# Query projections of two attentions: plain float products become three passes over halves

## The diff under test

Both query projections become three passes over halves. In the first attention ScalarE makes the high halves of W_Q and of the transposed tokens, and VectorE the low halves; they lie in memory that other tiles use later, among it the staging buffer, so that the splitting of later weights waits for the queries. The transposes go in two pairs with a unit of values between them. In the second attention W_Q comes already split from DRAM (GpSimd splits it during the first attention: 28 tiles instead of 24), so that its load is 2 MB and no longer 1 MB; the tokens are split as in the first. Its quarters of work done ahead before the queries' scores go from 3, 2, 1 to 3, 2, 4, 1, the total over the kernel being the same.

```diff
-    LATER, LATER_SLOTS = 3, 8
+    LATER, LATER_SLOTS = 3, 10
...
         if G == 0:
+            sp.wait_ge(self.q_ps, self.N_CH)
             self.load_later(sp, 0)
...
# first attention, TensorE
-                for u in range(nv // 2 - 1):
-                    project_v0(u)
+                project_v0(0)
                 pe.wait_ge(x_in, 32)
                 pe.wait_ge(self.k_done, nk)
-                transpose_tokens(pe, core, ZT, z, z_done, zT_ps, zT_done)
-                project_v0(nv // 2 - 1)
-
-                pe.wait_ge(w_in_q, 16)
+                transpose_tokens(pe, core, ZT, z, z_done, zT_ps, zT_done, tiles=range(2))
+                project_v0(1)
+                transpose_tokens(pe, core, ZT, z, z_done, zT_ps, zT_done, tiles=range(2, NT))
+                for u in range(2, nv // 2):
+                    project_v0(u)
+
                 pe.wait_ge(zT_done, NT)
                 for ch in range(n_ch):
...
-                        last = pe.matmul(core.bank[QB[ch % 2]][:, :], wq[:, c, ch * P:(ch + 1) * P], zT[:, c, :],
-                                         start=(c == 0), stop=(c == NC - 1))
+                        if ch == 0:
+                            pe.wait_ge(wq_lo_done, c + 1)
+                        last = three_passes(pe, core.bank[QB[ch % 2]][:, :], (wq_hi[c][:, n], wq_lo[:, c, n]),
+                                            (zT_hi[:, c, :], zT_lo[:, c, :]), c == 0, c == NC - 1)
...
# first attention, ScalarE
+                def split_wq_hi(c):
+                    act.wait_ge(w_in_q, 16)
+                    act.activation(wq_hi[c], wq[:, c, :], ACT.Copy).then_inc(wq_hi_done, 1)
...
+                for c in range(2):
+                    split_wq_hi(c)
+                self.copy_v(act, V0[0], 0, 0)
+                split_zT_hi(0)
+                split_zT_hi(1)
+                split_wq_hi(2)
+                self.copy_v(act, V0[1], 0, 1)
+                split_zT_hi(2)
+                split_zT_hi(3)
+                split_wq_hi(3)
+                for u in range(2, nv // 2):
                     self.copy_v(act, V0[u % 2], 0, u)
...
# first attention, VectorE
+                def split_wq_lo(c):
+                    dve.wait_ge(wq_hi_done, c + 1)
+                    dve.tensor_tensor(wq_lo[:, c, :], wq[:, c, :], wq_hi[c].bitcast(F32),
+                                      ALU.subtract).then_inc(wq_lo_done, 1)
+
+                def split_zT_lo(t):
+                    dve.wait_ge(zT_hi_done, t + 1)
...
+                split_wq_lo(0)
+                split_wq_lo(1)
+
+                dve.wait_ge(self.lo_done, 2 * NC)
+                split_zT_lo(0)
+                split_zT_lo(1)
+                split_wq_lo(2)
+                split_zT_lo(2)
+                split_zT_lo(3)
+                split_wq_lo(3)
...
# second attention
-            EARLY = (3, 2, 1)
+            EARLY = (3, 2, 4, 1)
...
-                sp.dma_start(wq[:, :, :], self.w_q.rearrange("(c p) n -> p c n", p=P)).then_inc(w_in_q, 16)
+                sp.dma_start(wq[:, :, :, :].bitcast(F32), self.w_q.rearrange("c p h n -> p c h n")).then_inc(w_in_q, 16)
...
                 ahead.tensor(pe, ("xa1 early", 0), EARLY[0])
-                transpose_tokens(pe, core, ZT, z, z_done, zT_ps, zT_done)
-                ahead.tensor(pe, ("xa1 early", 1), EARLY[1])
+                for i in range(2):
+                    transpose_tokens(pe, core, ZT, z, z_done, zT_ps, zT_done, tiles=range(2 * i, 2 * i + 2))
+                    ahead.tensor(pe, ("xa1 early", 1 + i), EARLY[1 + i])
...
-                        last = pe.matmul(core.bank[QB[ch % 2]][:, :], wq[:, c, ch * P:(ch + 1) * P], zT[:, c, :],
-                                         start=(c == 0), stop=(c == NC - 1))
+                        n = slice(ch * P, (ch + 1) * P)
+                        last = three_passes(pe, core.bank[QB[ch % 2]][:, :], (wq[:, c, 0, n], wq[:, c, 1, n]),
+                                            (zT_hi[:, c, :], zT_lo[:, c, :]), c == 0, c == NC - 1)
...
-                ahead.tensor(pe, ("xa1 early", 2), EARLY[2])
+                ahead.tensor(pe, ("xa1 early", 3), EARLY[3])
```

More of the change, by code:

```diff
@@ L213, in scalar, with transpose_tokens @@
         act.activation(self.sd[:, :], self.mv[:, :, 1], ACT.Sqrt, bias=eps).then_inc(self.std, 1)
-def transpose_tokens(pe, core, banks, src, src_ready, ps_ready, copied, base=0):
-    for t in range(NT):
+def transpose_tokens(pe, core, banks, src, src_ready, ps_ready, copied, base=0, tiles=range(NT)):
+    for t in tiles:
         pe.wait_ge(src_ready, base + t + 1)
@@ L281, in __init__ @@
         self.w_hi, self.w_lo = sb("w_hi", [P, NC, 1024], F32R), sb("w_lo", [P, NC, 1024], F32R)
+        with nc.sbuf_tensor("ahead_q_hi", [P, 2, 1024], F32R) as self.q_hi:
+            pass
         self.staging = sb("staging", [P, self.SLOTS, 512])
@@ L371, in __init__ @@
         self.later += tiles.sources
-        assert len(self.later) == self.LATER * self.LATER_SLOTS
+        assert len(self.later) <= self.LATER * self.LATER_SLOTS and len(self.later) % 2 == 0
         self.v_units = [(kc, h) for kc in range(4) for h in range(2)]
@@ L421, in sync_for_later @@
         if G < self.LATER_SLOTS:
-            for j in range(self.LATER * G, self.LATER * (G + 1)):
+            for j in range(self.LATER * G, min(self.LATER * (G + 1), len(self.later))):
                 self.spill_later(sp, j)
@@ L498, in run @@
             self.k = sb("k", [P, n_ch, KEYS])
+            with nc.sbuf_tensor("xa0_v0_first", [P, 2, 1024], F32), \
+                    nc.sbuf_tensor("xa0_zT_lo", [P, NC, TOK], F32R) as zT_lo:
+                pass
             self.v = [sb("v0", [P, 4, 1024])]
+            with nc.sbuf_tensor("xa0_wq_lo", [P, NC, 1024], F32R) as wq_lo:
+                pass
             self.v.append(sb("v1", [P, 4, 1024]))
@@ L502, in run @@
             wv_raw = self.v[0]
+            with nc.sbuf_tensor("xa0_zT_hi", [P, NC, TOK], F32R) as zT_hi:
+                pass
             prob = sb("prob", [P, 2 * per_ch, 512])
+            with nc.sbuf_tensor("xa0_wq_hi2", [P, 1024], F32R) as wq_hi2:
+                pass
             probT = sb("probT", [P, per_ch, 512])
@@ L509, in run @@
             wk_raw = q_all[:, :, :].rearrange("p a b -> p (a b)").rearrange("p (c n) -> p c n", c=NC)
-            z, zT = q_all, prob[:, 0:4, :]
+            z = q_all
             wo_hi, wo_lo = [w[:, :, :].rearrange("p a b -> p (a b)").rearrange("p (c n) -> p c n", c=n_ch)
@@ L527, in run @@
             wo_in = semaphores(core, "xa0", "wo_in0 wo_in1")
-            (x_in, wo_hi_done, wo_lo_done, o_hi_done, o_lo_done, w_in_q, mask_in, bias_done, z_done, zT_ps, zT_done,
-             q_ps, q_done, s_ps, s_done, e_done, r_done, p_done, pT_ps, pT_done, o_ps, o_done, y_ps,
+            (x_in, wo_hi_done, wo_lo_done, o_hi_done, o_lo_done, w_in_q, wq_hi_done, wq_lo_done, mask_in, bias_done,
+             z_done, zT_ps, zT_hi_done, zT_done, self.q_ps, q_done, s_ps, s_done, e_done, r_done, p_done, pT_ps, pT_done, o_ps, o_done, y_ps,
              y_done) = semaphores(core, "xa0", """
-             x_in wo_hi wo_lo out_hi out_lo wq_in mask_in bias_done z_done zT_ps zT_done
+             x_in wo_hi wo_lo out_hi out_lo wq_in wq_hi wq_lo mask_in bias_done z_done zT_ps zT_hi zT_done
              q_ps q_done scores_ps masked exp_done inv_done prob_done probT_ps probT_done out_ps out_done y_ps
              y_done""")
+            q_ps = self.q_ps
+            with nc.sbuf_tensor("xa0_wq_hi3", [P, 1024], F32R) as wq_hi3:
+                pass
             tern.open(ctx)
+            wq_hi = [ahead.q_hi[:, 0, :], ahead.q_hi[:, 1, :], wq_hi2[:, :], wq_hi3[:, :]]
             norm, next_norm = Norm(core, ctx, "xa0_ln", z_done), NextNorm(core, "xa0")
@@ L764, in _, with split_zT_hi @@
                 act.wait_ge(self.lo_done, 2 * NC)
-                for u in range(nv // 2 - 1):
-                    self.copy_v(act, V0[u % 2], 0, u)
[L767 to L772, removed]
+                def split_wq_hi(c):
+                    act.wait_ge(w_in_q, 16)
+                    act.activation(wq_hi[c], wq[:, c, :], ACT.Copy).then_inc(wq_hi_done, 1)
+                def split_zT_hi(t):
+                    act.wait_ge(zT_ps, t + 1)
+                    act.activation(zT_hi[:, :, t * P:(t + 1) * P],
+                                   core.bank[ZT[t % 2]][:, :].rearrange("p (c n) -> p c n", c=NC),
+                                   ACT.Copy).then_inc(zT_hi_done, 1)
+                for c in range(2):
[9 more added lines that the diff above has]
+                for u in range(2, nv // 2):
+                    self.copy_v(act, V0[u % 2], 0, u)
                 for c in (0, 1):
@@ L870, in _ @@
                 norm.vector(dve, x, z)
+                def split_wq_lo(c):
[4 more added lines that the diff above has]
+                    dve.wait_ge(zT_hi_done, t + 1)
+                    at = slice(t * P, (t + 1) * P)
```

(41 more changed lines are left out.)

## The computation

```python
# layer 0: 16 heads of 64           layer 1: 16 heads of 32
Q = (input_Q @ W_Q)                 # 512 tokens x 512, by 512 x 1024
q = shape(H @ Wq, Lq) * dph ** (-0.5)   # 512 tokens x 512, by 512 x 512
...
scores = jnp.einsum('bhqd,bhkd->bhqk', Q, K) / np.sqrt(D_K)
attn = jax.nn.softmax(scores, axis=-1)
context = jnp.einsum('bhqk,bhkd->bhqd', attn, V)
x = x + context @ W_O
```

## Baseline

| what | value |
|---|---|
| time, median of 3 runs | 1123.19 us (1119.89 to 1123.58) |
| the profiled execution: time, span | 1119.24 us, 1117.4 us |
| granted TensorE clock, mean | 0.997 of full speed |
| TensorE busy | 1083.5 us, 97% |
| TensorE weight loads | 831.8 us, 74% |
| VectorE busy | 538.2 us, 48% |
| ScalarE busy | 468.6 us, 42% |
| GpSimd busy | 246.7 us, 22% |
| DMA | 157.90 MB, mean 141 GB/s |

### Profiler output for the unedited kernel

The page is one execution under the profiler, slowest core; times in us unless marked ns, Lnnn a source line. Parts: engine busy times, 40 slices in busy tenths (PEclk is TensorE's granted clock), DMA queues, the critical chain, the costliest instruction groups (busy, mean ns, idle before and its releaser), DMA issues. The chain is left out here.

```text
span 1117.4 us, 18335 instructions
## 1 busy us (share of the span) xinstructions
PE 1083.5 (97%) x7382; PEld 831.8 (74%) x7382; DVE 538.2 (48%) x1143; ACT 468.6 (42%) x893; POOL 246.7 (22%) x238
## 2 busy tenths in 40 slices
PE   7999999999999999999999999999999999899988
PEld 5657777777777777778977888767657766678867
DVE  5112323222224554354547322676726687748875
ACT  4433333345554333351112222276436677536531
POOL 0003434100000000050452664096002000064400
PEclk9999999999999999999999999999999999999989
DMA  8125565533432433260722231564366553350031
GB/s 311 53 103 213 187 227 202 208 117 113 151 116 80 135 112 119 88 219 17 297 77 84 76 95 38 207 217 155 128 239 235 196 209 115 133 189 1 2 151 38
DMA packets 62741, 157.90 MB, mean 141 GB/s; under 512 B 5824, under 2 KB 15424, under 8 KB 57024
## 3 DMA queue, kind: packets, MB, share of 16 engines
q1 hardware_dynamic: 51424, 127.09, 32.7%
q10 hardware_dynamic: 11232, 29.63, 7.3%
HBM read 109.51 MB, written 47.19 MB: 140 GB/s over the span
## 5 line engine op out<-in xcount | busy, mean ns | idle before, releaser
L234 PE MATMUL bank<-ahead_ctx_hi,ahead_w_hi 128*128 128x512 f32 x384 | 157.4, 410 | 8.3 <-DVE ahead_w_lo L859 7.5
L234 PE MATMUL bank<-ahead_ctx_hi,ahead_w_lo 128*128 128x512 f32 x384 | 150.8, 393 | 0.0
L234 PE MATMUL bank<-ahead_ctx_lo,ahead_w_hi 128*128 128x512 f32 x384 | 150.5, 392 | 0.0
L905 DVE COPY xa_q_all<-bank 128x128 f32<-128x128 f32 x32 | 9.3, 291 | 205.9 <-PE bank L697 205.9
L234 PE MATMUL bank<-xa_wv_hi,ahead_ctx_hi 128*128 128x512 f32 x256 | 99.8, 390 | 0.0
L234 PE MATMUL bank<-xa_wv_lo,ahead_ctx_hi 128*128 128x512 f32 x256 | 99.6, 389 | 0.0
L234 PE MATMUL bank<-xa_wv_hi,ahead_ctx_lo 128*128 128x512 f32 x256 | 99.6, 389 | 0.0
L476 ACT ACTIVATE xa_v<-bank 128x512 f32<-128x512 f32 x64 | 38.2, 598 | 132.4 <-PE bank L234 132.3
L234 PEld LDWEIGHTS bank<-ahead_ctx_hi,ahead_w_hi 128*128 128x128 f32 x384 | 72.7, 189 | 24.9 <-DVE ahead_ctx_lo L453 7.5
L234 PEld LDWEIGHTS bank<-ahead_ctx_hi,ahead_w_lo 128*128 128x128 f32 x384 | 72.5, 189 | 15.7
L234 PEld LDWEIGHTS bank<-ahead_ctx_lo,ahead_w_hi 128*128 128x128 f32 x384 | 72.7, 189 | 14.0 <-issue 0.2
(11 more groups left out here) (310 smaller groups left out, 2319.9 us busy)
## 6 DMA issues: line engine op xcount, KB each, us to landing
ahead_staging<-in_ff_w SPq DMA_DIRECT2D x32, 512.0 KB, 4.6
ahead_kv_d<-ahead_staging ACTq DMA_DIRECT2D x64, 256.0 KB, 2.3
xa_kv<-ahead_kv_d SPq DMA_DIRECT2D x16, 1024.0 KB, 7.5
xa_ctx_raw<-in_ctxT SPq DMA_DIRECT2D x32, 256.0 KB, 3.4
tiles_d<-ahead_staging SPq DMA_DIRECT2D x16, 512.0 KB, 3.8
ahead_ctx_d<-ahead_ctx_hi SPq DMA_DIRECT2D x6, 1024.0 KB, 4.9
ahead_ctx_d<-ahead_ctx_lo SPq DMA_DIRECT2D x6, 1024.0 KB, 7.0
ahead_ctx_hi<-ahead_ctx_d ACTq DMA_DIRECT2D x6, 1024.0 KB, 6.5
```

The lines of the kernel that those rows point to most:

```text
L234: last = pe.matmul(out, lhsT[i], rhs[j], start=start and n == 0, stop=stop and n == 2)
L905: dve.tensor_copy(q_all[:, 2 * g:2 * g + 2, S * b:S * b + S], core.bank[BO][:, 0:2 * S].rearrange("p (c s) -> p c s", c=2)).then_inc(o_don ...
```

## Timing with the edit

The edit hardly moved the run time (-0.39%).

The changed kernel takes 1117.23 us (median of 5 runs, 1116.66 to 1118.75), the kernel before 1121.33 us (5 runs beside it): a ratio of 0.9961 with a 95% interval of 0.995 to 0.9973, or 4 us less. In a later series the same kernel took 1114.36 us beside 1121.1 us, a ratio of 0.9938 (0.9913 to 0.9962).

What follows compares the result with a forecast made beforehand. It took TensorE to bound the kernel, busy 1083.5 of 1117.4 us. Savings of 5.7, 2.5 and perhaps 0.5 us plus a covered 0.86 us wait were summed to 9.5, less 1: about 8.5 us, giving 1114 us, range 1109.5 to 1118.5.

Steps and rivals of the forecast that it cites:

- the first stretch: First attention's query projection: 64 matmuls taking 27.63 us become 96 needing about 21.9 us, 5.7 us saved.
- the second: Second attention's query projection: 16 products go from 13.4 us to about 10.9 us, 2.5 us saved.
- Spreading the transposes: Transposes of the tokens: spreading them saves perhaps 0.5 us of waits.
- VectorE's subtractions: Ahead of the queries: added subtractions make about 8 us, against 13.83 us in which VectorE sat idle.
- wait for the doubled load of weights: Second attention's 2 MB load: expected wait 0 to 2 us, for which 1 us was taken off the gain.
- the work moved ahead of it: Before the second projection: four quarters of work, about 2.8 us only moved, cover the 0.86 us wait for weights.
- cycles taken from an unbroken stretch come off the end: Around both query projections, unbroken TensorE work: cycles taken there shorten the kernel, about 8.5 us after taking 1 us off.

## Review

### Why the prediction was right, and which step failed

**Main cause.** The kernel is faster because a product of 128x128 by 128x512 in three passes over halves costs TensorE 0.69 us and a plain float one 0.86 us, in stretches where TensorE works without a break. The Trainium skill ("FP8 and Floating Point Precision", TensorE Precision Notes) says that true FP32 takes four passes through the array; the trace agrees: 0.86 us over four is 0.215 us, close to the 0.23 us of one pass over halves. In the profiles the first query stretch puts the kernel 5.8 us ahead, and the second attention raises the lead from 1.6 to 4.3 us. The time fell by 4.1 us, from 1121.33 to 1117.23 us, and by 6.7 us in a second series.

**The terms.** The prediction put 5.7 us on the first stretch and 2.5 us on the second; the products took 5.5 and 2.4 us less (27.6 to 22.1 and 13.4 to 11.0 us). Spreading the transposes was put at 0.5 us; the first product started 0.43 us earlier. It let VectorE's subtractions vanish in idle time; they were done at 41.66 us, and the first product came at 44.15. It allowed 0 to 2 us of wait for the doubled load of weights; it was 1.48 us, against 0.86 us for the single one, so the work moved ahead of it did not cover it. The forecast of 1114 us, in a range of 1109.5 to 1118.5, held for both series, but that 1114.36 us came so near is partly luck: the forecast started from 1123.19 us, the median of three executions, where the two series gave 1121.33 and 1121.1 us, and the gain was 6.7 us and not 8.5.

**The step that failed** is that cycles taken from an unbroken stretch come off the end, less 1 us. The two stretches gave the 8.5 us in the profiles (5.8 and 2.7), but the time kept 4.1 us of them in the first series and 6.7 us in the second. With the first attention's part alone the first scores started 5.6 us earlier, but the kernel took only 2.7 us less. Two things took the rest, both far from the change. Pauses of TensorE behind transfers grew in the profile by 0.8 us at 475, 1.3 us at 718 and 0.3 us at 960 us (one of 2.23 us in place of two of 0.99 and 0.96). And TensorE ran at half clock behind pauses, in three stretches that the profile of the kernel before did not have, at 1.3 to 1.7 us each. How much of that an execution has goes with its time: with a mean granted clock of 0.997 the changed kernel took 1112.34 and 1112.64 us and the kernel before 1119.33 to 1120.30, about 7 us between them; with 0.994 the changed kernel took 1116.07 and 1116.24 us. All five executions of the first series had 0.992 to 0.994, which goes with their smaller gain.

**What changed the pauses at 475 and 960 us** is TensorE's code. The profile's page of the changed kernel has 7430 matmuls and 7430 weight loads of TensorE and 59 packets of 16 KB in a queue of kind instruction, or 252 instructions to a packet. The change adds 32 pairs of instructions to the first attention. This moves the moments at which these packets are fetched, and two of them fell into transfers that TensorE waits for. Added to the kernel before, 32 pairs of tiny matmuls that do nothing else made a pause of 0.73 us appear at 481 us and one of 2.04 us take the place of the two near 966 us, and the kernel took 1122.45 us beside 1121.16 (ratio 1.0017, 1.0007 to 1.0027). 48 more pairs in the changed kernel took the first away and brought back two pauses of 1.07 and 0.65 us. The Trainium skill ("Runtime: NRT & Kernel Launch", Instruction fetch mechanics) says that code is refilled in blocks of 16 KiB of 256 instructions, at a cost mostly hidden. The trace agrees on the size; the cost is not hidden where the transfer it falls into is one that TensorE is about to need: 3.1 us instead of 2.0 for a 256 KB store. By the profile this is worth about 1 us, 0.8 us at 475 and 0.3 at 960.

**What stays open.** The pause at 718 us was 0.71 us before and 1.76 to 2.52 us in every kernel with the first part; the 256 KB stores that it waits for landed later (12.9 us instead of 11.5 from issue, medians of three), and packets of code do not explain that. Nor is it known why the clock falls in one execution and not in another. A pause of 1.84 or 1.85 us near 1060 us stands in six profiles, and half clock followed it in three; it followed other pauses of 1.87 to 2.52 us, and twice a pair of 1.49 and 0.93 us, while one of 2.04 us in the kernel before with more instructions had none behind it. Extra matmuls in three pauses of the changed kernel ended the stretches there, but another came at 972 us, and the kernel took 1114.53 us against 1114.36 us without. The Trainium skill ("TensorE: Matmul & The Clock Gate", Part 1) says that the clock is throttled by default and released by activity, which fits the stretches that stood behind pauses. With the extra matmuls in both kernels the change gained 4.8 us, with the lower clock in most executions of the changed one.

### What to carry to other kernels

Where a product of plain floats is bound by TensorE and its operands can be split in idle time of other engines, three passes over halves save a fifth of it. Do not carry the saving to the end unreduced: look for the later waits that a transfer ends, since those need not shorten, and sort repeated executions by their granted clock before explaining a microsecond. A kernel whose time moves by 1 us may owe it to where its code packets fall, which any edit that changes the number of instructions shifts; a few instructions more or less are a cheap test for that.

### What the runs showed of the hardware

A plain float matmul of 128x512 stands in the trace as two pairs of weight load and matmul, 0.43 us each. A 16 KB packet of code delays the landing of a 256 KB store by 1.1 us (2.0 to 3.1 us), so the number of TensorE instructions moves waits hundreds of microseconds later. The granted clock fell to 0.5 behind pauses of 1.84 to 2.52 us, and behind two of 1.49 and 0.93 us, in some executions and not in others; executions of the changed kernel at mean clocks of 0.997 and 0.994 differed by about 3.7 us. Times of one program differed by up to 6.4 us between executions (1112.34 to 1118.75 us for the changed one).
